# Maxima subtracted by fp32 matmuls from a repeated column, and 32-column tiles in one cross attention, in a four-layer decoder

## The chip, the cores and the metric

One Trainium2 chip, all eight cores, each with one of the eight sequences of the batch and the same program; no core speaks with another. The metric is the device time of the slowest core, in microseconds.

## The reference, cut to what matters

Four pre-norm layers on x of shape (8, 128, 256), 16 heads throughout, and a fixed context of the same shape. The outer structure is

```python
x = x + L0_attn(norm(x));  x = x + L0_xattn(norm(x), ctx);  x = x + L0_ffn(norm(x))
x = x + L1_attn(norm(x));  x = x + L1_xattn(norm(x), ctx);  x = x + L1_ffn(norm(x))
x = x + L2_attn(norm(x));  x = x + L2_xattn(norm(x), ctx);  x = x + L2_ffn(norm(x))
x = x + L3_attn(norm(x));  x = x + L3_xattn(ctx, ctx, norm(x));  x = x + L3_ffn(norm(x))
```

Four attentions use softmax over 128 keys with head dimension 16: layer 1's (causal), layer 1's cross attention (queries, keys, values and output projection through weights; x, the query weight, its output o and the output weight rounded to int8 steps), layer 2's (rotary positions) and layer 3's (ALiBi and a window mask). For each head

```python
attn = softmax(q @ k.T * scale + mask)      # exp(s - max) / sum(exp(s - max))
out  = attn @ v
```

Layer 1's feed-forward quantises its three weights (256 x 1024 each) and its activations in blocks of 32 to a common power of two ("MX"); layer 3's feed-forward rounds its three weights to -1, 0 and 1.

## The kernel before, in words

One core holds the whole of its sequence: 128 tokens on 128 partitions, 256 features in the free dimension. Everything lies in SBUF; the weights come by DMA on the SP queue in the order in which they are wanted. Each engine has one program written out by hand (`tensor_program` L263, `scalar_program` L881, `vector_program` L1097, `gpsimd_program` L1579, `sync_program` L1662), and each executes strictly in its order. They meet only by semaphores: `inc(key)` counts up when an instruction ends, `at(key)` is the count to wait for. There is no planner: where a piece of side work stands in an engine's program is where it was written.

A stage goes like this. DVE takes mean and variance of the new x from PSUM (`norm`, L1098), POOL makes the power -0.5 (`rstd_of`, L1580), DVE writes h, PE turns h (`features`, L282), ACT copies the turned halves to `hT` (`hT_copy`, L882), PE projects, DVE and ACT copy q, k and v, PE makes scores, and so on to `down` (L335), which adds the residual and, behind fillers, the projection.

**An attention** (`scores` L474, `softmax_values` L489, `maxima` L1201, `exps` L947, `normalise` L1207). PE makes the scores twice: queries on partitions in banks 0 to 3, from which DVE takes the maximum over the keys (four reduces of four heads each, negated, into 16 columns of `ng`), and keys on partitions in banks 4 to 7, from which the exponentials are taken. So the maxima, one a query, must be subtracted along the free dimension of banks 4 to 7. For this PE turns the 16 columns (L493), ACT rounds them to fp32r (`max_hi`, L908), DVE takes the rest (`max_lo`, L1137), and PE adds both to each head with one fp32r matmul against a selecting table, `pick` (L499). ACT then takes the exponentials of four heads at a time, and PE weighs the values: in layers 1, 2 and 3 with 32-column tiles, the values of a head as stationary operand and E as the moving one, with a second matmul against ones for the sums. Layer 1's cross attention weighs the other way round: E (128 x 128) is stationary and 17 columns (16 values and a one) move (L526), so that its output o has tokens on partitions.

**Fillers** (`warm`, L276) are matmuls of 512 columns whose result nobody reads; the tables `FILL`, `FILL_MAXIMA`, `FILL_EXP` and `FILL_DOWN` (L257 to L260) say how many stand ahead of which wait.

**Weight pieces.** The three MX weights of layer 1's feed-forward are made ready in 12 pieces of 512 columns, beside layers 0 and 1. `mx_blocks(n)` (DVE, L1289) takes the block maxima of weight n into the buffer `mxb`; `mx_weight(i)` (DVE, L1308) makes four operations; `mx_weight(i)` (POOL, L1592) adds and subtracts to round; `mx_weight(i)` (PE, L665) turns the piece and ACT (L994) copies it. DVE's piece i waits for POOL's piece i - 2, POOL's for PE's turn of i - 2 (two buffers). Before, the pieces stand as follows on DVE: 0 to 3 in layer 0, 4 and 5 after layer 1's norm, 6 before its maxima, 7 after them, 8 before the cross attention's maxima, 9 and 10 after them, 11 in the feed-forward. `q8_weight(n)` (L1239) rounds the cross attention's query and output weights to int8 steps, `ternary(n)` (L1471) layer 3's weights; `conv_diagonal` (L1442) adds a diagonal to 16 tables of layer 3's long convolution, between layer 2's maxima and `normalise`.

**ACT's tables.** Exp and Silu are of different tables. The program has no loads written in; each stands immediately ahead of the first instruction that wants another table.

## Time and profile before

| | us |
|---|---|
| three timed runs | 282.17, 282.37, 284.34 |
| median | 282.37 |
| span of the profiled execution, first to last instruction, slowest core | 278.3 |
| median less span | 4.07 |
| PE, DVE, ACT, POOL busy | 236.8, 159.4, 68.1, 63.5 |

The timed run holds what lies around the span (the start of the program and its end) as well. Busy time of PE includes the fillers (173 matmuls of 426 ns, 49.8 us together), so it is no sign of work that has to be done. In a timeline, a row merges instructions of one line that follow one another; its duration is from the first start to the last end, its count is behind the x, and the bracket says how long the engine had stood idle and for whom. A plain fp32 matmul appears as two records, an fp32r one or a turn as one. The chain is that of waits, from the last instruction backwards.

### The profile page before, as it was taken

Reading aid. Unit: us, or ns where it says so; the run is one execution under the profiler, and the core shown is the slowest. Engines: PE = TensorE matmul, PEld = TensorE weight load, DVE = VectorE, ACT = ScalarE, POOL = GpSimd, SP = SyncE. Lnnn points to the kernel's source line nnn. Section 1 sums busy time; section 2 is a strip of 40 time slices with the busy share of each in tenths; the row PEclk is TensorE's granted clock in tenths of the full one; section 3 lists DMA queues with packets and bytes.
Section 4 is the critical chain, followed back from the end, with each engine's and each line's share of the span. In section 5 each row is a group of like instructions: output and inputs, shape, how many; then the busy total and the mean of one; then the engine's idle time right before and its main releaser. Section 6 shows DMA issues by size and latency. Waiting matters only on the chain.

```text
span 278.3 us, 4458 instructions; the slowest of 8 cores (275.4 to 278.3 us)
## 1 busy us (share of the span) xinstructions
PE 236.8 (85%) x1880; PEld 176.0 (63%) x1880; DVE 159.4 (57%) x332; ACT 68.1 (24%) x144; POOL 63.5 (23%) x63
## 2 busy tenths in 40 slices
PE   5985999999986968897564798999999999599786
PEld 3852745669664645684221386889999976384365
DVE  2569508882879846863569548732091741844812
ACT  2162425052221331303040104032132103030030
POOL 5010000728085043063033320000013400000600
PEclk9797557999999998955967899999999999959999
DMA  6899997099460019500000000060000000000000
GB/s 110 276 266 337 323 337 248 1 288 315 184 266 0 2 26 221 189 2 0 1 0 1 0 2 2 0 228 0 2 0 2 1 0 2 0 2 0 0 2 19
DMA packets 7674, 25.46 MB, mean 91 GB/s; under 512 B 1747, under 2 KB 5075, under 8 KB 6245
## 3 DMA queue, kind: packets, MB, share of 16 engines
q1 hardware_dynamic: 7654, 25.17, 28.7%
q8 instruction: 15, 0.25, 0.4%
q14 instruction: 5, 0.04, 0.1%
HBM read 25.04 MB, written 0.13 MB: 90 GB/s over the span
## 4 chain that ended last, share of the span: by engine, by line
PE 58%; DVE 16%; issue 13%; POOL 7%; ACT 2%; DMA 2%; SPq 0%; POOLq 0%; DVEq 0%; ACTq 0%
PE bank L267 55%; DVE ng L1204 3%; POOL mxw L1588 2%; POOL mxq L1590 2%; DVE ng L1163 2%; DMA w<-in_w 2%; POOL E L1575 2%; DVE h L1108 1%; DVE mxw L1319 1%; POOL rstd L1583 1%; PE bank L672 1%; ACT hT L885 1%; DVE stats L1100 1%; DVE mxw L1317 1%; DVE mxw L1324 1%
## 5 line engine op out<-in xcount | busy, mean ns | idle before, releaser
L267 PE MATMUL bank<-identb 128*128 128x512 bf16 x173 | 49.8, 426 | 1.5 <-DVE ng L1204 1.5
L1588 POOL TENSOR_TENSOR mxw<-mxw 128x512 f32<-128x512 f32 x13 | 22.1, 1701 | 75.8 <-DVE mxw L1324 62.0
L267 PEld LDWEIGHTS bank<-identb 128*128 128x128 bf16 x173 | 17.1, 106 | 21.6 <-issue 7.2
L1583 POOL TENSOR_TENSOR rstd<-ve,mhalf 128x1 f32<-128x1 f32 x12 | 6.6, 550 | 99.2 <-DVE ve L1104 99.2
L267 PE MATMUL bank<-hT,w 128*128 128x128 f32 x172 | 22.5, 291 | 3.1 <-ACT hT L885 1.8
L267 PEld LDWEIGHTS bank<-hT,w 128*128 128x128 f32 x172 | 21.3, 204 | 4.6 <-issue 2.3
L267 PE MATMUL bank<-nm,pick 64*128 64x128 f32 (+1 forms) x96 | 17.9, 337 | 3.9 <-DVE nm L1139 3.2
L885 ACT COPY hT<-bank 128x128 f32<-128x128 f32 x22 | 4.8, 269 | 63.8 <-PE bank L288 63.8
L267 PEld LDWEIGHTS bank<-nm,pick 64*128 64x128 f32 x96 | 15.1, 234 | 7.5 <-DVE nm L1139 5.2
L1204 DVE TENSOR_REDUCE ng<-bank 128x4 f32<-128x512 f32 x16 | 9.9, 681 | 10.5 <-PE bank L267 10.5
L1590 POOL TENSOR_TENSOR mxq<-mxw 128x512 bf16<-128x512 f32 x12 | 15.6, 1300 | 0.9
L1163 DVE TENSOR_REDUCE ng<-bank 128x2 f32<-128x512 f32 x16 | 10.1, 682 | 4.8 <-PE bank L267 4.8
L1100 DVE BATCH_NORM_STATS2 stats<-bank 128x6 f32<-128x256 f32 x8 | 3.5, 432 | 16.4 <-PE bank L267 16.4
L267 PE MATMUL bank<-w1x,w2f 128*128 128x128 f32 x112 | 12.7, 275 | 0.0
L267 PEld LDWEIGHTS bank<-w1x,w2f 128*128 128x128 f32 x112 | 12.6, 192 | 0.0
L672 PE MATMUL bank<-identb,mxq 128*128 128x128 bf16 x48 | 5.2, 247 | 7.3 <-POOL mxq L1590 6.0
L267 PEld LDWEIGHTS bank<-mxraw 128*128 128x128 f32 x96 | 11.1, 192 | 0.1
L267 PE MATMUL bank<-mxraw 128*128 128x64 f32 x96 | 11.0, 273 | 0.0
L944 ACT ACTIVATE w2f<-bank 128x512 f32<-128x512 f32 x16 | 8.6, 608 | 9.7 <-PE bank L267 9.7
L1319 DVE TENSOR_TENSOR mxw<-mxraw,mxb 128x512 f32<-128x512 f32 x12 | 10.3, 862 | 0.0
L950 ACT ACTIVATE E<-bank 128x512 f32<-128x512 f32 x16 | 8.6, 602 | 5.7 <-PE bank L267 5.6
L1648 POOL TENSOR_TENSOR E<-E,w1x 128x512 f32<-128x512 f32 (+1 forms) x4 | 4.5, 1133 | 23.5 <-ACT E L988 23.5
(255 smaller groups left out, 434.7 us busy)
## 6 DMA issues: line engine op xcount, KB each, us to landing
w2f<-in_w2f SPq DMA_DIRECT2D x1, 4104.0 KB, 19.6
mxraw<-in_mx SPq DMA_DIRECT2D x3, 1024.0 KB, 20.0
w0f<-in_w0f SPq DMA_DIRECT2D x3, 1024.0 KB, 14.5
w<-in_t SPq DMA_DIRECT2D x3, 768.0 KB, 7.1
w<-in_w SPq DMA_DIRECT2D x1, 2048.0 KB, 28.3
w0f<-in_w2f SPq DMA_DIRECT2D x1, 2048.0 KB, 10.1
mxraw<-in_ssm SPq DMA_DIRECT2D x1, 2048.0 KB, 14.7
w<-in_w SPq DMA_DIRECT2D x4, 256.0 KB, 5.2
```

The source lines that it names most:

```text
L267: return e.matmul(out, lhsT, rhs, start=start, stop=stop, skip_group_check=True)
L672: i_ = e.transpose(bb[:, to:to + 128], mxq[i % 2][:, q * 128:q * 128 + 128], identb[:, :])
L885: e.copy(hT[:, c, :], psum[4 * c][:, 0:128]).then_inc(*inc("hT", L, c))
L944: e.activation(E0[:, u % 2, hd:hd + 2, :], psum[EXPB[u][r]][:, :].rearrange("p (c t) -> p c t", c=2), ACT.Exp, scale=8 ** -0.5).then_inc(* ...
L950: e.activation(E[:, r * 512:r * 512 + 512], psum[4 + r][:, :], ACT.Exp, scale=0.25).then_inc(*inc("exp", L, r))
L1100: e.bn_stats(stats[:, :], src).then_inc(*inc("stats", L))
L1163: e.tensor_reduce(ng[:, o_:o_ + 2], psum[MAXB[g][r]][:, :].rearrange("p (c s) -> p c s", c=2), AX, ALU.max, negate=True).then_inc(*inc("ne ...
L1204: e.tensor_reduce(ng[:, 4 * r:4 * r + 4], psum[r][:, :].rearrange("p (c w) -> p c w", c=4), AX, ALU.max, negate=True).then_inc(*inc("negma ...
L1319: e.tensor_tensor(u3, s3, hi, ALU.min).then_inc(*inc("mxu", *key, 1))
L1583: e.tensor_tensor(rstd[:, :], ve[:, :], mhalf[:, :], ALU.pow).then_inc(*inc("rstd", L))
L1588: e.tensor_tensor(u, u, c, ALU.add).then_inc(*inc("mxp", *key))
L1590: e.tensor_tensor(dst, u, c, ALU.subtract).then_inc(*inc("mxo", *key))
```

## The change

Eight things are changed.

1. `softmax_values` has no turn, no split and no `pick` matmul. After each of the four reduces PE subtracts these four heads with plain fp32 matmuls: the stationary operand is the head's column of `ng`, repeated 128 times, the moving one the identity. `max_hi` and `max_lo` go, and so do the fillers ahead of the turn and after the subtractions (4 or 5, 2 and 2 in each attention).
2. Layer 1's cross attention weighs in 32-column tiles: values and a one (16 + 1 of 32 columns, buffer `v32x`) are stationary, E moves. DVE copies one half of the result to SBUF, ACT the other, PE turns four times, and DVE divides in two products instead of one.
3. `ready(func)` loads ACT's table ahead, by a dummy activation of one column: Silu before layer 0's feed-forward, Exp before layer 1, Silu and Exp around layer 1's feed-forward, Silu in layer 2's, Silu after layer 3's attention.
4. Fillers: `FILL["L1x"]` 10 to 5, `FILL_DOWN["L1x"]` 8 to 4, those before layer 1's feed-forward 10 to 8.
5. Weight pieces on DVE: 4 before layer 1's norm, 5 and 6 after it, 7 and 8 before the cross attention's maxima, 9 after its output is rounded, 10 and 11 in the feed-forward. POOL, PE and ACT follow: POOL does 4 before layer 1's power, 5 and 6 before the cross attention's, 7 and 8 before the feed-forward's, 9 to 11 behind it.
6. Block maxima: those of the second weight stand between the two gates of layer 0's feed-forward, those of the third before layer 1's maxima; two buffers `mxb` in place of one.
7. In the cross attention PE and ACT do the output weight (`q8_weight(1)`) before the pieces, not after.
8. `ternary(1)` stands before layer 3's maxima, not after.

```diff
@@ tables
-        FILL = {"L0x": 4, "L0F": 8, "L1": 7, "L1x": 10, ...
-        FILL_MAXIMA = {"L0x": 4, "L1": 5, "L1x": 4, "L2": 4, "L3": 5}
+        FILL = {"L0x": 4, "L0F": 8, "L1": 7, "L1x": 5, ...
+        FILL_MAXIMA = {"L0x": 4}
-        FILL_DOWN = {"L1": 7, "L1x": 8, "L2": 7, "L3": 7, "L3x": 16}
+        FILL_DOWN = {"L1": 7, "L1x": 4, "L2": 7, "L3": 7, "L3x": 16}
@@ PE, softmax_values
-                bk = take(0, "maxlo", L)
-                warm(bk, FILL_MAXIMA[L])
-                w.wait_ge(*at("negmax", L, 3))
-                e.transpose(bk[0:16, 0:128], ng[:, 0:16], ident[:, :]).then_inc(*inc("maxT", L))
-                warm(take(1, *(("oT", L, 0) if L in ATTENTION else ("o", L))), 2)
-                w.wait_ge(*at("maxlo", L))
                 for r in range(4):
+                    w.wait_ge(*at("negmax", L, r))
                     for c in range(4):
                         j = 4 * r + c
-                        i = mm(psum[4 + r][:, c * 128:c * 128 + 128], pick[:, j * 128:j * 128 + 128], nm[:, 0:128],
+                        i = mm(psum[4 + r][:, c * 128:c * 128 + 128], ng[:, j:j + 1].broadcast_to([128, 128]), ident[:, :],
                                stop=c == 3)
                     i.then_inc(*inc("cols", L, r))
-                warm(psum[1], FILL_EXP)
...
-                            i = mm(bk[:, hd * 17:hd * 17 + 17], E[:, j * 128:j * 128 + 128], v17x[:, hd * 17:hd * 17 + 17],
-                                   start=r + c == 0, stop=True)
-                    i.then_inc(*inc("pv", L))
+                            i = mm(bk[32 * c:32 * c + 32, b * 128:b * 128 + 128], v32x[:, 32 * hd:32 * hd + 32],
+                                   E[:, j * 128:j * 128 + 128], start=b == 0, stop=b == 1)
+                        if b:
+                            i.then_inc(*inc("pv", L, a))
+                    bk = take(3, "o", L)
+                    for r in range(4):
+                        w.wait_ge(*at("u", L, r // 2))
+                        i = e.transpose(bk[:, r * 128:r * 128 + 128], gated[:, r * 128:r * 128 + 128], ident[:, :])
+                    i.then_inc(*inc("turned", L))
@@ PE, l1f
-                mx_weight(11)
+                for i in range(9, 12):
+                    mx_weight(i)
@@ ACT
-                max_hi(L)
                 exps(L)
+                if L == "L1x":
+                    w.wait_ge(*at("pv", L, 1))
+                    e.copy(gated[:, 256:512], psum[2][:, 0:256]).then_inc(*inc("u", L, 1, sem="act_u"))
...
+            def ready(func):
+                w.wait_ge(*at("mhalf"))
+                e.activation(junk[:, :], mhalf[:, :], func)
...
             v_copy("L1x", 6)
+            ready(ACT.Silu)
             for i in range(2):
                 mx_weight(i)
             hT_copy("L0F")
@@ DVE
-            for half in range(2):
-                gate(half, ("silu0", half), ("gate0", half, 1), 5 + 2 * half, 512, ("gated0", half))
+            gate(0, ("silu0", 0), ("gate0", 0, 1), 5, 512, ("gated0", 0))
             mx_blocks(1)
+            gate(1, ("silu0", 1), ("gate0", 1, 1), 7, 512, ("gated0", 1))
+            mx_weight(4)
             norm_sum("L1")
-            for i in range(4, 6):
+            for i in range(5, 7):
                 mx_weight(i)
             k_copy("L1", 2)
-            mx_weight(6)
+            mx_blocks(2)
             maxima("L1")
-            max_lo("L1")
             q8_weight(0)
-            mx_weight(7)
             normalise("L1")
...
-            mx_blocks(2)
-            mx_weight(8)
+            for i in range(7, 9):
+                mx_weight(i)
             maxima("L1x")
-            max_lo("L1x")
             q8_weight(1)
-            for i in range(9, 11):
-                mx_weight(i)
             normalise_l1x()
...
             q8(o[:, :], "o")
+            mx_weight(9)
             norm_sum("L1F")
             w.wait_ge(*at("norm", "L1F"))
-            w.wait_ge(*at("mxo", "w", 2, 2))
+            w.wait_ge(*at("mxo", "w", 2, 0))
             mx(h[:, :], 8, 3, 7.5, ("h",), 0)
             mx_out(gq[:, 0:256], 0, 8, ("h",))
-            mx_weight(11)
+            w.wait_ge(*at("mxo", "h"))
+            for i in range(10, 12):
+                mx_weight(i)
...
             k_copy("L3", 2, 128)
+            ternary(1)
             maxima("L3")
-            ternary(1)
-            max_lo("L3")
             ternary(2)
@@ POOL
-            w.wait_ge(*at("l0xkz", 1))
-            e.memset(v17x, 1.0).then_inc(*inc("ones", "L1x"))
+            w.wait_ge(*at("l0xvz"))
+            e.memset(v32x, 1.0).then_inc(*inc("ones", "L1x"))
...
-            for i in range(2, 4):
+            for i in range(2, 5):
                 mx_weight(i)
             rstd_of("L1")
-            for i in range(4, 8):
+            for i in range(5, 7):
                 mx_weight(i)
             rstd_of("L1x")
-            for i in range(8, 11):
+            for i in range(7, 9):
                 mx_weight(i)
             rstd_of("L1F")
-            mx_weight(11)
+            for i in range(9, 12):
+                mx_weight(i)
```

## Rows read from the trace of the kernel before

**Rows 1.** The cores, then the page: clock in 40 slices, the chain's shares.

```profile
core 3: 278.3 us, clock 0.896
...
PEclk9797557999999998955967899999999999959999
...
PE 58%; DVE 16%; issue 13%; POOL 7%; ACT 2%; DMA 2%; SPq 0%; POOLq 0%; DVEq 0%; ACTq 0%
```

**Rows 2.** Timeline, 84 to 103 us: start, duration, engine, instruction, count, idle time before it.

```profile
86.45 2.47 DVE L1204 TENSOR_REDUCE ng<-bank 128x4 f32<-128x512 f32 x4
...
89.58 0.28 DVE L1139 TENSOR_TENSOR nm<-bank,nm 16x128 fp32r<-16x128 f32 x1 [0.66 <-ACT nm L910]
...
89.91 2.00 PE L267 MATMUL bank<-nm,pick 64*128 64x128 f32 x16 [0.23 <-DVE nm L1139]
...
90.86 2.07 ACT L950 ACTIVATE E<-bank 128x512 f32<-128x512 f32 x4
...
92.38 1.96 PE L267 MATMUL bank<-E,tables 128*32 128x128 f32 x64
...
97.04 1.03 PE L267 MATMUL bank<-w,oT 128*128 128x256 f32 x4
...
98.10 0.43 DVE L1100 BATCH_NORM_STATS2 stats<-bank 128x6 f32<-128x256 f32 x1 [1.17 <-PE bank L267]
...
100.94 0.55 POOL L1583 TENSOR_TENSOR rstd<-ve,mhalf 128x1 f32<-128x1 f32 x1
```

**Rows 3.** Timeline, 103 to 140 us, layer 1's cross attention.

```profile
103.33 0.35 DVE L1237 TENSOR_SCALAR q8t<-q8t,q8s 128x256 f32<-128x256 f32 x1
...
106.68 0.52 PE L288 MATMUL bank<-ident,q8t 128*128 128x128 f32 x2
...
107.54 2.02 PE L267 MATMUL bank<-hT,wqT 128*128 128x128 f32 x16 [0.34 <-ACT hT L885]
...
111.49 2.48 DVE L1204 TENSOR_REDUCE ng<-bank 128x4 f32<-128x512 f32 x4 [2.51 <-PE bank L267]
...
117.47 6.85 PE L267 MATMUL bank<-w,E 128*128 128x17 f32 x32
...
124.65 0.42 DVE L1221 TENSOR_TENSOR o<-bank,rec 128x256 f32<-128x256 f32 x1
...
134.09 0.43 DVE L1100 BATCH_NORM_STATS2 stats<-bank 128x6 f32<-128x256 f32 x1 [6.50 <-PE bank L267]
```

**Rows 4.** Timeline, 222 to 278 us, layer 3's attention.

```profile
237.79 2.48 DVE L1204 TENSOR_REDUCE ng<-bank 128x4 f32<-128x512 f32 x4 [6.28 <-PE bank L267]
...
243.56 3.67 PE L267 MATMUL bank<-nm,pick 64*128 64x128 f32 x16 [2.52 <-DVE nm L1139]
...
248.13 3.00 PE L267 MATMUL bank<-E,tables 128*32 128x128 f32 x64
...
254.89 0.43 DVE L1100 BATCH_NORM_STATS2 stats<-bank 128x6 f32<-128x256 f32 x1 [2.29 <-PE bank L267]
```

**Rows 5.** Timeline, 43 to 75 us, layer 0's feed-forward.

```profile
60.97 0.43 ACT L885 COPY hT<-bank 128x128 f32<-128x128 f32 x2 [0.93 <-PE bank L288]
...
61.42 1.28 ACT L988 ACT_TABLE_LOAD   x1
...
62.71 0.68 DVE L1324 TENSOR_TENSOR mxw<-mxw,mxb 128x512 f32<-128x512 f32 x1
...
67.17 1.27 POOL L1590 TENSOR_TENSOR mxq<-mxw 128x512 bf16<-128x512 f32 x1
```

**Rows 6.** Timeline, 139 to 172 us, layer 1's feed-forward.

```profile
139.31 0.42 DVE L1317 TENSOR_SCALAR mxw<-mxraw 128x512 int32<-128x512 int32 x1
...
140.85 0.68 DVE L1324 TENSOR_TENSOR mxw<-mxw,mxb 128x512 f32<-128x512 f32 x1
...
144.39 0.69 DVE L1263 TENSOR_REDUCE mxs<-gated 128x16 f32<-128x512 f32 x1 [1.61 <-POOL mxq L1590]
...
149.80 1.24 DVE L1269 TENSOR_SCALAR mxl<-mxs 128x16 f32<-128x16 f32 x1
```

70 lines of the change are left out of this document (38 added, 32 removed).

## The prediction

> **What bounds the kernel now.** I read the cores first, then the chain of waits, then one timeline per stage. The page's first line has all eight cores within 2.9 us of each other, so the slowest, core 3, stands for all. Its span is 278.3 us [rows 1]; the median of the three runs is 282.37, so 4.07 us lie around the span, and I add them again at the end. No single engine bounds the kernel. PE carries 58% of the chain and DVE 16%, with hand-overs to ACT and POOL between them [rows 1]: within a stage each engine waits for the one before it. A removed instruction is therefore worth what it takes off a stage's last wait. Of the granted clock, two dips matter here, two slices at half near 118 to 132 us and one at 243 to 250 us [rows 1]; both lie in an attention that the change rewrites. I go stage by stage, and call T0 the start of an attention's first maximum reduce.
>
> **The attention's chain.** In layer 1 the four reduces start at 86.45. After the last of them PE turns 16 columns, ACT and DVE split them in two (DVE ends at 89.86), PE subtracts by 16 one-record matmuls in 2.00 us, two fillers follow, and weighing takes 1.96, ending at 94.34 [rows 2]. That is T0 + 7.9. In the new form nothing is turned or split, and PE subtracts the first four heads after the first reduce. Each subtraction is now a plain fp32 matmul, which the trace records twice. Nothing in the trace loads a stationary operand from one repeated column. The nearest row is a projection of the same form: 16 records in 2.02 us, of which some 0.17 is the last one's tail, so 0.116 a record and 0.232 for two [rows 3]. Sixteen cost 16 x 0.232 = 3.7 us, where they cost 2.0. PE can begin at T0 + 0.8: the first reduce lasts 0.6 to 0.7 and the second half of the scores ends about there. Four heads take PE 0.93 us and DVE 0.6, so PE never waits for DVE again. Subtracting ends at T0 + 4.5, exponentials of the first three groups run beside it, and weighing ends at T0 + 4.5 + 2.0 = T0 + 6.5. **Gain 1.4 us** where weighing is unchanged. Bounds for a record: 0.10 (then 0.5 us more gain) to the 0.229 that a subtraction record took at half clock, 3.67 / 16 [rows 4] (then 3.6 us less). I take 0.116, the row of the same form; the matmuls follow the scores without a gap, so the missing fillers should not cost the clock here.
>
> **Layer 0's feed-forward, the tables.** Each table load is followed by a dummy activation of about 0.2 us. The one for Silu is put ahead of two piece copies of ACT and the copies of the turned features. There ACT was idle 0.93 us before its feature copy [rows 5]; the load takes 1.28 [rows 5], the activation 0.2, so the gate matmuls start 0.6 later, and the old load ran beside these matmuls, for whose product Silu then still waited. **Loss 0.6.** The others lie where ACT is idle for longer, and where they leave the path (before layer 3's last Silu) PE's own gate matmuls end later than Silu's product is wanted: nothing. The Trainium skill ("ScalarE: Activation LUTs", What ACT_TABLE_LOAD costs) adds a drain of about 1.38 us to the 1.28 us load; here no drain shows: layer 1's first Exp, at 90.86, has no idle time between it and its load [rows 2]. With the drain this loss would be about 2.0.
>
> **Layer 1, moved pieces.** The fifth weight piece is now quantised before layer 1's norm. DVE has room, since the block maxima of the second weight move between the gates, but POOL then works on that piece until about 0.7 us after the norm wants its power: **loss 0.7**. DVE then has two pieces, the key copy and the 3.3 us of block maxima of the third weight, ahead of the maxima, where it had three pieces; T0 comes at 86.6, against 86.45. The old run lost PE's start of the scores to POOL, this one loses DVE's. Weighing ends at 86.6 + 6.5 = 93.1 against 94.34, and the seven fillers ahead of the down projection keep the distance of 2.7 to it [rows 2]: **layer 1 ends 1.25 earlier**, both losses included.
>
> **From layer 1 to its cross attention.** POOL's power for the norm starts at 100.94 although the statistics were there from 98.10 + 0.85, because POOL was at piece 7, which had waited for PE [rows 2]. That piece moves behind the norm: **gain 2.0**. The quantised features are ready at 103.68, but PE reaches their turning at 106.68, behind bias matmuls and ten fillers at half clock [rows 3]. With five fillers, at full clock since PE no longer waits for POOL's last piece, PE arrives 0.4 after the features: **gain 2.6**.
>
> **The cross attention's weighing.** Before, 32 records of 17 columns against E as stationary took 6.85 us (0.214 each, half clock), and o stands at 125.07, T0 + 13.6 [rows 3]. Now E moves past 32-column tiles. That is the shape of layer 1's weighing without its ones part: 64 records there take 1.96 [rows 2], so 32 take 1.0. The last exponential ends at T0 + 5.4, its tiles at T0 + 5.8. Then a copy of 0.4 on each of DVE and ACT, DVE's starting at about T0 + 6.0 because it first ends the weight's int8 rounding, four turns of one record, 0.6, a reciprocal of 0.3 and two products of 0.3: o at T0 + 7.9. **Gain 5.7.** From o to the statistics of the next norm the old run took 9.0 us, with PE waiting for POOL's pieces in a row and eight fillers at half clock. Now only two pieces, done by POOL before, stand there; the int8 rounding of o takes 2.2, the turn, copy, bias and projection 2.7: 4.9. **Gain 4.1.** With the above, this norm starts 1.25 + 4.6 + 9.8 = 15.65 us earlier.
>
> **Layer 1's feed-forward pays.** Three pieces are now finished there instead of one. (a) POOL's two operations on piece 9 run beside DVE's quantising of h. Where POOL works, a DVE operation that reads SBUF is held up to POOL's end: 1.24 us for one on 16 columns [rows 6]. I price it at 1.2 for one chain. (b) Piece 10 costs DVE another 2.2, the stretch that piece 11 takes from 139.3 to 141.5 [rows 6]. (c) After two pieces in a row POOL ends 5.05 us behind DVE (63.39 to 68.44) [rows 5], after one some 2.8 (141.53 to just before 144.39, where DVE has waited for it) [rows 6]: 2.3. **Loss 5.7**, with bounds 2 (POOL gets in between) and 7.5 (held twice). The Trainium skill ("SBUF — State Buffer", SBUF: two separate sides) has the pair as an exclusive lock for the whole instruction, with a DVE operation blocked that has two SBUF inputs or a two-port mode; by it the second POOL operation holds DVE as well, and (a) would be up to 2.4.
>
> **Layer 2.** DVE adds the diagonal after the maxima and then normalises; its start moves up by the wait and subtraction removed, 0.66 + 0.28 [rows 2]. PE's 1.4 are hidden behind DVE: **gain 0.9**.
>
> **Layer 3.** DVE was idle 6.28 us before the maxima, then quantised a ternary weight before its split, so that PE stood 2.5 us, fell to half clock, subtracted in 3.67 and weighed in 3.00; statistics at 254.89, T0 + 17.1 [rows 4]. The weight (3 us) now fits the idle stretch, T0 stays, and weighing ends at T0 + 6.5. The other weight ends at T0 + 5.5 beside it. Down follows 2.7 later, statistics 1.05 after that: T0 + 10.25. **Gain 6.85.** Other stages are not changed.
>
> **Sum:** 15.65 - 5.7 + 0.9 + 6.85 = 17.7 off the span: 260.6, with 4.07 around it 264.7 us. Against the median that is 6.3% less. Gains of PE in layer 1 that depend on clock (the five fillers, features, projection) are the least certain part.
>
> **The rivals.** *A, the cross attention stays at half clock* (fewer fillers, as it was before): fillers 1.1, projection 1.8, scores 1.0, subtraction 3.6, tiles and turns 1.0 late, 8.5 in all: 273 us. For it speaks that this stretch had the longest dip; against it that the cause seen there, PE waiting for POOL and for the ACT copies, goes. *B, layer 1's feed-forward hides its pieces* because DVE's gaps let POOL in: 5.7 less, 259 us. Against it speaks how far POOL falls behind after two pieces [rows 5]. *C, the repeated column is dearer to load*, say 0.05 more a record: 128 records, 6.4 us, 271 us. No row excludes it. *D, slower:* subtraction at half clock in all four attentions, because its fillers are gone. Place: the 16 matmuls after the scores. Price: 128 records x 0.113 = 14.5, and weighing 1.0 more in three of them, 17.6 in all, and A's projection and fillers on top, 2.9: 285 us. It decides where a record costs over 0.116 + 17.7 / 128 = 0.254, or half clock also spreads to the projections. Against it: PE's busy stretch from the scores on is longer than before. *E, no effect within 1%*: the moved pieces eat the gain in layer 1 and the idle of layer 3 is filled otherwise; 282 us.
>
> **Numbers.** Forecast 0.60, A 0.11, B 0.12, C 0.09, D 0.05, E 0.03. Faster by over 1% 0.92, within 1% 0.03, slower 0.05; 1% is about what a measurement of this kernel tells from no change. The range goes from B's 259 to 272.5, where A begins.
>
> **Signs.** Right: the subtractions in 3.7 to 3.9 us with 32 records an attention, starting during the reduces; weighing in the cross attention near 1 us, o near T0 + 8; POOL free when layer 1's second norm wants it; no half-clock slice in layer 3; layer 1's feed-forward 5 to 6 us longer from its statistics to the next. Wrong: a record well over 0.12 us at full clock, a dip where the 17-column records stood, or statistics of layer 3's down projection later than T0 + 11.

## The result and the profile after

The kernel after takes 263.58 us (median of four runs, 261.96 to 264.05), the kernel before 283.28 us beside it. The ratio is 0.929, with a 95% interval of 0.925 to 0.934. Forecast were 264.7 us and a range of 259.0 to 272.5. The profiled execution took 263.33 us. In some executions the cores of a part of the chip run at a lower granted clock and take some per cent longer; such executions and such cores are left out of every comparison below.

From the list of cores and the page of after (the clock in 40 slices, the chain's shares):

```profile
core 6: 261.5 us, clock 0.902
```

```profile
PEclk9886557799999799999557699999999999999999
...
PE 51%; DVE 18%; issue 15%; POOL 8%; ACT 3%; DMA 3%; SPq 1%; POOLq 0%; DVEq 0%; ACTq 0%
```

These answer to [rows 1]: the span is 16.8 us shorter, the dip of layer 3 has gone. The one near 130 us is another: before it lay in the cross attention, now it lies in layer 1's feed-forward. The chain runs less through PE and more through DVE and POOL. A stage below is the time from one norm's statistics to those of the next. From layer 1's cross attention on it repeats within 0.03 us from core to core where the clock does the same (before's layer 3 within 0.16), so its differences can be read to a tenth of a us, also where whole runs spread more. The stages ahead of that are less alike: layer 1's attention took 23.97 to 24.21 us on seven cores of after and 22.62 on the eighth. The values are those of most cores; the forecast of each stage is put together from the terms of the prediction, the delay by POOL's piece counted in layer 1:

```
stage                        before   after  change  forecast
layer 0 FFN                   15.67   15.67    0.0     +0.6
layer 1 attention             24.76   24.1    -0.7     -1.85
layer 1 cross attention       35.98   20.84  -15.1    -14.4
layer 1 FFN                   22.61   29.27   +6.7     +5.7
layer 2 attention             21.92   20.85   -1.1     -0.9
layer 2 cross, layer 2 FFN    48.36   48.36    0.0      0
layer 3 attention             27.8    21.12   -6.7     -6.85
sum of the changes                           -16.9    -17.7
```

Two of these values hold a fall of the clock that one core of after escapes: 22.62 us in layer 1 (core 5) and 27.75 in its feed-forward (core 0, whose cross attention took 22.47 in turn). And on the slowest core layer 0's feed-forward took 16.15 us before and 16.62 after, of which more below.

Layer 1's attention, timeline of core 6, the slowest (start, duration, engine, instruction, count, idle time before it):

```profile
73.64 0.43 DVE L1113 BATCH_NORM_STATS2 stats<-bank 128x6 f32<-128x256 f32 x1 [1.30 <-PE bank L269]
73.83 1.27 POOL L1599 TENSOR_TENSOR mxq<-mxw 128x512 bf16<-128x512 f32 x1
...
84.25 1.30 DVE L1315 TENSOR_SCALAR mxb<-mxb 128x64 f32<-128x64 f32 x1
...
85.81 2.48 DVE L1211 TENSOR_REDUCE ng<-bank 128x4 f32<-128x512 f32 x4
86.55 5.46 PE L269 MATMUL bank<-ident,ng 128*128 128x128 f32 x32 [1.51 <-DVE ng L1211]
...
91.93 1.95 PE L269 MATMUL bank<-E,tables 128*32 128x128 f32 x64
...
97.66 0.43 DVE L1113 BATCH_NORM_STATS2 stats<-bank 128x6 f32<-128x256 f32 x1 [2.10 <-PE bank L269]
```

Against [rows 2]: nothing is turned or split any more, and the subtraction starts 0.74 us after the first reduce; but the 32 records take 5.46 us, not 3.7 (5.20 to 5.46 on seven cores, 3.84 on the eighth). PE had stood 1.51 us before them. The weighing ends 8.1 us after the first reduce's start, where it was 7.9. The cross attention:

```profile
98.57 0.55 POOL L1592 TENSOR_TENSOR rstd<-ve,mhalf 128x1 f32<-128x1 f32 x1 [13.06 <-DVE ve L1117]
...
100.97 0.35 DVE L1249 TENSOR_SCALAR q8t<-q8t,q8s 128x256 f32<-128x256 f32 x1
...
101.46 0.38 PE L290 MATMUL bank<-ident,q8t 128*128 128x128 f32 x2
...
106.13 2.49 DVE L1211 TENSOR_REDUCE ng<-bank 128x4 f32<-128x512 f32 x4 [0.53 <-PE bank L269]
...
106.94 3.84 PE L269 MATMUL bank<-ident,ng 128*128 128x128 f32 x32
...
110.71 1.19 PE L269 MATMUL bank<-E,w 128*32 128x128 f32 x32
...
113.21 0.49 DVE L1233 TENSOR_TENSOR o<-bank,rec 128x128 f32<-128x128 f32 x2
...
118.50 0.43 DVE L1113 BATCH_NORM_STATS2 stats<-bank 128x6 f32<-128x256 f32 x1 [1.04 <-PE bank L269]
```

The power for the norm now starts 0.91 us after the statistics at 97.66, where [rows 2] have 2.84. Against [rows 3]: PE turns the features 0.14 us after they are ready, where it was 3.0 late; the tiles take 1.19 us for the 17 columns' 6.85; o ends 7.57 us after the first reduce's start (13.58 before); from there to the statistics are 4.80 us (9.02 before).

Layer 1's feed-forward, where 6.7 us are given back:

```profile
121.27 1.27 POOL L1599 TENSOR_TENSOR mxq<-mxw 128x512 bf16<-128x512 f32 x1
121.34 1.24 DVE L1281 TENSOR_SCALAR mxl<-mxs 128x8 f32<-128x8 f32 x1
...
125.82 3.60 PE L269 MATMUL bank<-mxT,E 128*128 128x512 bf16 x8 [0.47 <-ACT E L1049]
...
127.42 1.75 DVE L1331 TENSOR_TENSOR mxw<-mxraw,mxb 128x512 f32<-128x512 f32 x1
...
129.09 1.75 DVE L1333 SCALAR_TENSOR_TENSOR mxw<-mxw,mxb 128x512 f32<-128x512 f32 x1
...
130.76 0.68 DVE L1336 TENSOR_TENSOR mxw<-mxw,mxb 128x512 f32<-128x512 f32 x1
...
132.93 1.26 POOL L1599 TENSOR_TENSOR mxq<-mxw 128x512 bf16<-128x512 f32 x1
134.29 0.69 DVE L1275 TENSOR_REDUCE mxs<-gated 128x16 f32<-128x512 f32 x1 [2.25 <-POOL mxq L1599]
...
145.82 1.91 PE L269 MATMUL bank<-mxT,E 128*128 128x256 bf16 x8
...
147.77 0.43 DVE L1113 BATCH_NORM_STATS2 stats<-bank 128x6 f32<-128x256 f32 x1 [2.65 <-PE bank L269]
```

Against [rows 6]: the small operation of 1.24 us now stands ahead of the gates as well; DVE's reduce of the gated product waits for POOL's last piece 15.8 us after the statistics, where it was 144.39 less 134.09, 10.3 us. DVE's last piece ends at 131.44, 2.85 us before that reduce, as it did before (141.53 and 144.39); but this piece now takes 4.36 us where it took 2.22, because two of its operations meet POOL and last 1.75 each. The last eight matmuls run at half clock; on core 0 they keep the full one:

```profile
145.72 1.04 PE L269 MATMUL bank<-mxT,E 128*128 128x256 bf16 x8
```

Layer 3, to be read against [rows 4]:

```profile
221.44 1.01 DVE L1486 TENSOR_SCALAR w<-w,tc 128x1536 f32<-128x1536 f32 x1
...
227.80 2.48 DVE L1211 TENSOR_REDUCE ng<-bank 128x4 f32<-128x512 f32 x4 [3.36 <-PE bank L269]
...
228.61 3.84 PE L269 MATMUL bank<-ident,ng 128*128 128x128 f32 x32
...
232.38 1.95 PE L269 MATMUL bank<-E,tables 128*32 128x128 f32 x64
...
238.10 0.43 DVE L1113 BATCH_NORM_STATS2 stats<-bank 128x6 f32<-128x256 f32 x1 [2.10 <-PE bank L269]
```

The ternary weight lies in the idle stretch, which has shrunk from 6.28 to 3.36 us, and the statistics come 10.30 us after the first reduce's start.

### The profile page after: what moved, and what is told of

It reads as the page before. It is cut to its first block, busy times and chain, and to the rows that moved or that the text cites. A ratio compares the mean times of both kernels' runs of the same rounds, so it can differ in the third digit from the quotient of the medians.

```text
span 261.5 us, 4494 instructions; the slowest of 8 cores (255.6 to 261.5 us)
## 1 busy us (share of the span) xinstructions
PE 225.9 (86%) x1899; PEld 173.0 (66%) x1899; DVE 160.1 (61%) x330; ACT 69.1 (26%) x147; POOL 64.0 (24%) x63
## 4 chain that ended last, share of the span: by engine, by line
PE 51%; DVE 18%; issue 15%; POOL 8%; ACT 3%; DMA 3%; SPq 1%; POOLq 0%; DVEq 0%; ACTq 0%
PE bank L269 50%; POOL mxw L1597 3%; DMA w<-in_w0x 3%; POOL mxq L1599 2%; POOL E L1584 2%; DVE h L1121 1%; DVE mxw L1331 1%; POOL rstd L1592 1%; SPq L1674 1%; DVE mxw L1336 1%; DVE ng L1170 1%; DVE x L1310 1%; DVE mxb L1310 1%; ACT hT L889 1%; DVE gated L1341 1%
## 5 line engine op out<-in xcount | busy, mean ns | idle before, releaser
L269 PE MATMUL bank<-identb 128*128 128x512 bf16 x128 | 35.3, 417 | 0.0
L269 PEld LDWEIGHTS bank<-identb 128*128 128x128 bf16 x128 | 12.8, 105 | 15.3 <-issue 4.7
L269 PE MATMUL bank<-hT,w 128*128 128x128 f32 x172 | 20.9, 278 | 2.1 <-ACT hT L889 2.1
L269 PEld LDWEIGHTS bank<-hT,w 128*128 128x128 f32 x172 | 19.7, 192 | 3.6 <-issue 2.4
L269 PE MATMUL bank<-ident,ng 128*128 128x128 f32 x128 | 17.0, 296 | 1.5 <-DVE ng L1211 1.5
L269 PEld LDWEIGHTS bank<-ident,ng 128*128 128x128 f32 x128 | 16.2, 208 | 2.1 <-DVE ng L1211 1.7
L954 ACT ACTIVATE E<-bank 128x512 f32<-128x512 f32 x16 | 9.6, 598 | 20.4 <-PE bank L269 20.4
L994 ACT ACTIVATE E<-bank 128x512 f32<-128x512 f32 (+1 forms) x8 | 4.6, 571 | 18.7 <-PE bank L269 18.7
## 6 DMA issues: line engine op xcount, KB each, us to landing
mxraw<-in_mx SPq DMA_DIRECT2D x3, 1024.0 KB, 17.5
```

Of the source, the lines that this page charges most:

```text
L269: return e.matmul(out, lhsT, rhs, start=start, stop=stop, skip_group_check=True)
L954: e.activation(E[:, r * 512:r * 512 + 512], psum[4 + r][:, :], ACT.Exp, scale=0.25).then_inc(*inc("exp", L, r))
```

## The experiments

Each is compared by its stages in one profiled execution. The whole times that count, with those of the kernel before beside them:

```
run                        from     us                              before beside it
e1 weight back             after    265.12 to 266.27 (four)         284.81
e2 weight first            before   277.97                          284.81
e3 subtraction only        before   274.9, 276.07, 278.02           284.81
e4 tiles only              before   284.56                          284.81
e5 fillers in scores       after    263.68, 264.26                  283.2 to 285.47
e6 Silu load late          after    263.53 to 264.28 (four)         283.2 to 285.47
e7 pieces spread           after    259.2 to 260.38 (three)         283.2 to 285.47
e8 seventeen columns       after    265.14 to 267.21 (five)         283.2 to 285.47
e9 fillers before gates    e7       260.81                          280.63 to 282.0
e10 fillers back           after    267.06                          280.63 to 282.0
e11 POOL waits             after    265.42, 266.08                  280.63 to 282.0
e12 e7, e5 and more        e7       257.38                          281.13 to 284.53
```

Where one execution counts, its time alone gives no verdict.

**Layer 3: which part gave the gain?** The first two move one ternary weight, the third puts the new subtraction alone into the kernel before; there the two fillers behind the subtraction stay.

```
e1, kernel after:               e2, kernel before:
-            ternary(1)         +            ternary(1)
             maxima("L3")                    maxima("L3")
+            ternary(1)         -            ternary(1)
             ternary(2)                      max_lo("L3")
e3, kernel before:
-                e.transpose(bk[0:16, 0:128], ng[:, 0:16], ident[:, :])...
-                        i = mm(..., pick[:, j * 128:j * 128 + 128], nm[:, 0:128],
+                    w.wait_ge(*at("negmax", L, r))
+                        i = mm(..., ng[:, j:j + 1].broadcast_to([128, 128]), ident[:, :],
```

> The kernel after, with the ternary rounding of the first of layer 3's two weights behind the maxima again. Theory (what counted was that PE's subtraction stood behind a DVE operation queued after the rounding, and that operation is gone): DVE ends both roundings 6.0 us after the maxima, 3.0 later than now, normalises later, and layer 3's down statistics come 1.8 us later than in the kernel after; subtraction stays at 3.8 us. Rival (the rounding's place itself gave the gain, by keeping PE busy): the subtraction falls back towards 7 us for 32 records at half clock and the statistics come 5 to 7 us later.

> The kernel before, with only that rounding moved ahead of layer 3's maxima; turn, split and selecting matmuls stay. Theory: the 2.5 us stand and the half clock of layer 3 go, its statistics come at T0 + 11.6 in place of T0 + 17.1: 5.5 us less, ratio 0.981. Rival (the gain of layer 3 is the fp32 subtraction's): under 1 us less, ratio 0.997 to 1.

> The kernel before, with only the fp32 subtraction from the repeated column in the four attentions (turn, split and the fillers ahead of them go; weighing, pieces, tables and other fillers stay). Theory: 1.4 us in layer 1, 0.9 in layer 2, 1.4 in the cross attention, and some 5 in layer 3 because nothing on PE waits behind the roundings: 8 to 9 us less, ratio 0.970. Rival (32 records cost what they gain in chain, or half clock comes where fillers went): layers 1 and 2 within 0.5 us of before, or slower, and only layer 3's 5 us: ratio 0.982 or more.

Layer 3 took 22.31 us in e1 (1.2 more than after's 21.12), 24.10 in e2 (3.7 less than before's 27.8) and again 22.31 in e3 (5.5 less). Read on cores 4 to 7, that is under the 1.8 expected of e1 and the 5.5 of e2, and far from the rivals of both. So the new subtraction alone brings 5.5 of the 6.7 us and the weight's place alone 3.7; together they overlap, because either one removes PE's wait of 2.5 us behind the weight and with it the half clock of the subtraction. The 1.2 us that the weight costs in e1 and e3 are DVE's: both roundings then stand between the maxima and `normalise`. Two rows of PE in e2, then two in e3, show the weighing:

```profile
239.12 2.00 PE L267 MATMUL bank<-nm,pick 64*128 64x128 f32 x16 [0.23 <-DVE nm L1139]
...
242.02 3.14 PE L267 MATMUL bank<-E,tables 128*32 128x128 f32 x64
```

```profile
235.79 3.84 PE L267 MATMUL bank<-ident,ng 128*128 128x128 f32 x32
...
239.99 1.96 PE L267 MATMUL bank<-E,tables 128*32 128x128 f32 x64
```

With the old subtraction the weighing still fell to half clock; with the new one it did not. Over all stages e3 was 6.9 us shorter than before (layer 1 by 1.0, layer 2 by 0.9, layer 3 by 5.5; the cross attention was 0.4 longer, layer 1's FFN 0.2). Layers 1 to 3 are near what was expected; the 1.4 us of the cross attention are missed. There o came 9.8 us after the first reduce, 3.8 earlier than before, and the stage still was no shorter: PE then waited 2.93 and 2.02 us for POOL's pieces 9 and 10, and the first reduce itself came 1.5 us later in the stage. So the pieces set the end of that stage as long as they stood there. Some 10 of the 16.9 us come with the rest of the change: tiles, fillers and pieces.

**The 32-column tiles, alone and taken back.** e4 puts the tiles into the kernel before, e8 takes them out of the kernel after.

```
e4, kernel before (e8: the reverse, kernel after):
-                            i = mm(bk[:, hd * 17:hd * 17 + 17], E[:, ...], v17x[:, hd * 17:hd * 17 + 17],
+                            i = mm(bk[32 * c:32 * c + 32, ...], v32x[:, 32 * hd:32 * hd + 32], E[:, ...],
+                        i = e.transpose(bk[:, ...], gated[:, r * 128:r * 128 + 128], ident[:, :])
```

> The kernel before, with only the 32-column weighing of layer 1's cross attention; pieces 9 and 10 stay behind its maxima. Theory: PE's 6.85 us become about 1.2, but DVE's two pieces end at 121.7 and POOL's at 127.4 as before, so o comes 1 to 1.5 us earlier and the next norm at most 1.5: ratio 0.995 to 1. The moved pieces are what turns the tiles into time. Rival (the tiles are worth their 5.7 us alone): ratio 0.980.

> The kernel after, with the cross attention's weighing in 17 columns from a streamed V back in place of the 32-column tiles; all else stays. Theory (with the pieces gone from this place, the tiles are worth what the weighing's longer matmuls cost): the 64 matmuls take 7 to 7.5 us at the full clock and not 1.19 a group behind the exponentials, o comes 4 to 6 us later, and the stage grows from 20.8 to 25 to 27 us; the run is 268 to 270 us. Rival (the exponentials set the end of the weighing anyway): stage longer by under 1.5 us.

In e4 the cross attention went from 35.98 to 35.5 us, layer 1's FFN from 22.61 to 24.13 and layer 3 from 27.8 to 26.4, 0.4 less in all; next to nothing is gained in the stage that was edited. o came 12.1 us after the first reduce in place of 13.6, as expected, but from there to the statistics it took 10.0 us in place of 9.0: DVE's copy stood behind its two pieces and PE waited for POOL's. The feed-forward's 1.5 us are a down projection at half clock (1.91 us for 1.04). In e8 the cross attention went from 20.84 to 24.53 us, layer 1's FFN from 29.27 to 27.97 (its down projection kept the full clock, 1.04 us for 1.91), 2.4 more in all, with a fall of the clock in both kernels, here behind o and there in the down projection. The expectation of e8 was too large, and this is why (PE, core 1):

```profile
108.25 3.96 PE L269 MATMUL bank<-w,E 128*128 128x17 f32 x32
...
114.71 1.91 PE L269 MATMUL bank<-identb 128*128 128x512 bf16 x4
```

The expectation counts 64 matmuls; there are 32. At full clock the 17-column records take 0.124 us each and not the 0.214 of [rows 3], so o came 1.6 us later than in after (9.19 us after the first reduce), not 4 to 6. Another 2.1 us were lost behind o, where PE fell to half clock: four fillers take 1.91 us, and 1.03 in after. Of the 6.0 us by which the change brings o nearer to the maxima, then, the tiles hold 1.6, and 2.9 (6.85 less 3.96) is what the old form lost to the clock alone; the rest is the shorter subtraction's.

**Layer 1: why does the subtraction take 5.46 us?** e5 puts seven fillers between the halves of the scores.

```
                 for k in range(2):
+                    if L == "L1" and k:
+                        bk = take(4, "exp", L, 0)
+                        warm(bk, 7)
+                        mm(bk[:, :].rearrange("p (h s) -> p h s", h=4), identb[:, :],
+                           mask[1].unsqueeze(1).broadcast_to([128, 4, 128]), start=True)
...
-                seed("L1", (4, 1, 2, 3, 0))
+                seed("L1", (1, 2, 3, 0))
```

The mask that stood in bank 4 is written behind the fillers, since they use that bank.

> The kernel after, with seven more filler matmuls in bank 4 between the two halves of layer 1's scores. In the profile of after TensorE has no work for 1.51 us ahead of layer 1's subtraction, and 32 matmuls of that subtraction then take 5.46 us where the same 32 take 3.84 us in the cross attention, layer 2 and layer 3. Theory (the idle time let the clock fall, and the fillers hold it): the 32 matmuls take 3.84 us, layer 1's stage (norm statistics to norm statistics) falls from 24.1 to about 22.5 us, and the run is 1.6 us shorter. Rival (the clock falls whatever TensorE does just then, or falls a stage later instead): the stage is shorter and a later one longer by as much, sum 0 within 0.5 us. Second rival (the fillers only delay the scores): 0.5 us slower.

All eight cores subtract at full clock; this is core 0:

```profile
82.91 1.69 PE L269 MATMUL bank<-identb 128*128 128x512 bf16 x7
...
85.85 3.84 PE L269 MATMUL bank<-ident,ng 128*128 128x128 f32 x32
```

The stage fell by 1.05 us, to 23.07, on three cores (the others had 22.36 to 23.15), not 1.6: the fillers put the second half of the scores, and with it the subtraction, 0.46 us later. On two of the cores the clock fell a stage later instead (their cross attention subtracted in 5.46 us and took 22.47), as the first rival says, and then not in the feed-forward's down projection (27.75 us for 29.26); on six it did not fall in the attentions. Each core of e5 has one fall in layer 1's three stages, where seven of after's have two. The run's time did not show the gain: the profiled execution took 263.68 us, since its slowest core had 17.63 us in layer 0's FFN and 40.61 in layer 2's. In after itself one core of eight, with the same idle time of 1.52 us, subtracted in 3.84 and had 22.62 us for the stage: the fillers remove the fall here, but idle time alone doesn't decide it.

**Layer 0: the table's load.**

```
-            ready(ACT.Silu)
             for i in range(2):
                 mx_weight(i)
             hT_copy("L0F")
```

> The kernel after, without the Silu table loaded ahead in layer 0's FFN, so that ScalarE loads it at its first use there, as in the kernel before. By the prediction the load ahead costs 0.6 us in that stage: then layer 0's FFN falls from 15.67 to 15.1 us. By what the trace of after shows (the stage took 15.67 us in both kernels; GpSimd's piece 3 is what the residual's half waits for) nothing changes: within 0.2 us in that stage and in the run.

The stage stayed at 15.67 us on the two cores whose clock did not fall in it (the others had 16.57 to 17.27, their down projection took 4.4 us for 3.62). Like cores show where the 0.6 went. In after (core 4) PE's gates wait 0.93 us for ACT's features, in e6 0.51; but then:

```profile
55.45 7.38 PE L269 MATMUL bank<-hT,w0f 128*128 128x128 f32 x64 [0.93 <-ACT hT L889]
...
63.42 0.40 PE L675 MATMUL bank<-identb,mxq 128*128 128x128 bf16 x4 [0.38 <-POOL mxq L1599]
```

```profile
58.84 7.38 PE L269 MATMUL bank<-hT,w0f 128*128 128x128 f32 x64 [0.51 <-ACT hT L889]
...
67.23 0.40 PE L675 MATMUL bank<-identb,mxq 128*128 128x128 bf16 x4 [0.78 <-POOL mxq L1598]
```

The gates are 0.42 late in after (first fence), and the wait for POOL's piece 3, behind them and ahead of the residual, is 0.40 shorter. The second fence is e6's core 0, which comes later in time as a whole. On these cores the loss is real and hidden. On the slowest core of after, core 6, it isn't. PE reaches the gates later in the stage there (4.82 us after the statistics, on core 4 3.33), finds piece 3 ready and waits for nothing behind them:

```profile
61.84 7.38 PE L269 MATMUL bank<-hT,w0f 128*128 128x128 f32 x64 [0.97 <-ACT hT L889]
...
69.06 0.61 PE L675 MATMUL bank<-identb,mxq 128*128 128x128 bf16 x8
```

The slowest core of before (core 3) has the same order, the gates 4.34 us after the statistics and the stage 16.15 us; after has 16.62. Both values return in other runs: 16.15 on cores 5 and 7 of e2, without the load ahead, and 16.62 on four cores of e11, with it. So the load ahead costs 0.47 us on cores 1 and 6, and nothing on the other six. e6 has no core that comes late and keeps its clock, so it does not test this.

**Layer 1's FFN: can the 6.7 us be had back?** e7 spreads the pieces. VectorE does piece 7 in layer 1, 8 and 9 ahead of the cross maxima, 10 behind o, 11 in the FFN; GpSimd takes 5 to 7, 8 and 9, 10 and 11. So one piece leaves the FFN, and layer 1 gets one more. Two things change with it: layer 1 has two fillers fewer, and the first half of the gated product is quantised without a wait for piece 11.

```
             q8_weight(0)
+            mx_weight(7)
             normalise("L1")
...
-            for i in range(7, 9):
+            for i in range(8, 10):
                 mx_weight(i)
             maxima("L1x")
...
-            mx_weight(9)
+            mx_weight(10)
             norm_sum("L1F")
...
-            for i in range(10, 12):
-                mx_weight(i)
+            mx_weight(11)
...
-                if half == 0:
-                    w.wait_ge(*at("mxo", "w", 2, 3))
-                mx(gated[:, half * 512:half * 512 + 512], 16, 3, 7.5, ("i", half), 1 + half)
+                w.wait_ge(*at("mxo", "w", 2, 2 + half))
+                mx(gated[:, half * 512:half * 512 + 512], 16, 3, 7.5, ("i", half), 2 - half)
```

> The kernel after, with the pieces of the prepared weights placed otherwise: piece 7 on VectorE in layer 1 and its GpSimd part beside 5 and 6, pieces 8 and 9 ahead of the cross attention's maxima and on GpSimd ahead of layer 1's FFN's norm, piece 10 behind the cross attention's o, and only piece 11 left in layer 1's FFN. Theory (layer 1's FFN is longer by 6.7 us because pieces 9, 10 and 11 and GpSimd's chain behind them stand on its path, and the other places have room): layer 1's FFN falls from 29.3 to 23 to 25 us, the others stay within 0.5 us, and the run is 4 to 6 us shorter, 257.5 to 259.5 us. Rival (the pieces cost the same 1.5 to 2 us wherever they stand): layer 1, the cross attention and the FFN sum to the same 74.2 us within 1 us.

Layer 1's FFN took 22.87 us on four cores and 24.37 on the others, whose down projection ran at half clock. Like with like, that is 4.9 less than after at either level (27.75 and 29.27). Layer 1 took 21.9 to 23.9 us (25.3 on one core), the cross attention 20.84 (22.47 on three cores, where the clock fell). The ratio to before is 0.914 (0.905 to 0.924). The stage is where it was expected, the run just above its range. DVE's reduce of the gated product now starts 10.0 us after the statistics, 5.8 earlier: 2.25 of it is the wait for POOL's last piece, which no longer stands there, and the rest DVE's one piece fewer and its two held operations. No run separates the moved piece from the moved wait. In layer 1 the added piece costs nothing that can be seen: 23.9 us on cores 1 and 2, against 24.0 to 24.2 on like cores of after, with two fillers fewer.

**The clock in the FFN.** e9 is e7 with 24 fillers for the 8 ahead of the turning of h.

```
-                warm(bk, 8)
+                warm(bk, 24)
                 w.wait_ge(*at("mxo", "h"))
```

> The kernel with the pieces spread (e7), with 24 filler matmuls instead of 8 ahead of the turning of layer 1's FFN's h. In e7, as in after, TensorE stands 4.77 us there and the eight gate and up matmuls then take 3.59 us at the lower clock. Theory (the idle time lets the clock fall): the 24 fillers take 5.5 us and end before h is ready, the eight matmuls take 1.8 us, and the stage is 0.9 to 1.8 us shorter (22.9 and 24.4 us in e7, by the core), the run 0.9 to 1.8 us. Rival (the clock falls elsewhere instead, in the down projection or in layer 2): the stage gains, a later one loses as much. Second rival (the gate's product is not what the stage waits for): matmuls faster, the stage the same within 0.3 us.

On core 2 the gates ran at full clock, and nothing followed from it:

```profile
115.43 5.34 PE L269 MATMUL bank<-identb 128*128 128x512 bf16 x24
...
122.84 1.90 PE L269 MATMUL bank<-mxT,E 128*128 128x512 bf16 x8 [0.47 <-ACT E L1050]
```

The first product of the gates starts 8.6 us after the statistics, in e7 9.3 (124.56 less 115.25). The stage was 22.66 us for 22.87 all the same. 0.5 of the 0.7 is in this row of DVE, an operation on 16 columns that took 0.17 in e7 and now begins while POOL works (in e7 the one before it was held, 0.70 for 0.17):

```profile
125.79 1.26 POOL L1599 TENSOR_TENSOR mxq<-mxw 128x512 bf16<-128x512 f32 x1
125.87 1.22 DVE L1281 TENSOR_SCALAR mxl<-mxs 128x16 f32<-128x16 f32 x1
```

On core 3 the clock fell during the gates in spite of the fillers (3.23 us), and again in the down projection; its stage was 24.40, as in e7 with that fall. So the second rival holds, with a cause that it didn't name: on core 2, the one core at full clock, most of what the clock gives is lost to POOL.

**The cross attention's fillers.** e10 is after with ten and eight of them instead of five and four.

> The kernel after, with the cross attention's fillers as they were before: ten instead of five ahead of its feature turning, eight instead of four ahead of its down projection. The prediction gave 2.6 us of gain to the first and part of 4.1 us to the second, both at half clock. Theory from after's trace (full clock there, 0.236 us a filler): the first costs 1.2 us less the 0.3 us by which TensorE is early, the second 0.9 us: stage from 20.84 to 22.3 to 22.9 us. Rival (only POOL's pieces made TensorE late, and the fillers fit into its waits): 20.84 us within 0.3.

The stage took 22.78 us on four cores, 1.94 more, inside what was expected: fillers are on the path there, nine of them at 0.22 us each. The features are turned 1.08 us later from the statistics than in after. So of the forecast's 2.6 for this place 1.1 are the five fillers at full clock; the rest is what the lower clock of the kernel before added and that PE no longer waits for POOL's pieces first, which no run separates.

**The 1.24 us of a small operation.** e11 is after with GpSimd waiting for h's bounds.

```
             rstd_of("L1F")
+            w.wait_ge(*at("mxu", "h", 3))
```

> The kernel after, with GpSimd waiting until VectorE has bounded and scaled layer 1's FFN's h before it starts piece 9. Theory (a VectorE operation that begins while GpSimd works is held to the end of GpSimd's): the operation on 8 columns that took 1.24 us takes 0.17, h's quantised form and the gate matmuls come 1.07 us earlier from the norm's statistics; the pieces come up to 3.6 us later on GpSimd and run beside VectorE's pieces 10 and 11, so the stage of 29.27 us ends between 1.1 us earlier and 1 us later. Rival (that operation is long for another reason, its place behind the reduce): it stays at 1.2 us.

Now the operation takes 0.17 us, and the hold falls on the one that meets POOL later (core 0):

```profile
118.80 0.17 DVE L1281 TENSOR_SCALAR mxl<-mxs 128x8 f32<-128x8 f32 x1
...
120.45 1.50 POOL L1597 TENSOR_TENSOR mxw<-mxw 128x512 f32<-128x512 f32 x1 [3.01 <-DVE mxw L1291]
120.87 1.37 DVE L1299 TENSOR_TENSOR gq<-mxw 128x256 bf16<-128x256 f32 x1
...
122.03 1.33 POOL L1599 TENSOR_TENSOR mxq<-mxw 128x512 bf16<-128x512 f32 x1
122.27 1.37 DVE L1329 TENSOR_SCALAR mxw<-mxraw 128x512 int32<-128x512 int32 x1
...
143.46 1.04 PE L269 MATMUL bank<-mxT,E 128*128 128x256 bf16 x8
```

So the hold belongs to the overlap with POOL and not to the operation. h's turning came 6.3 us after the statistics (6.5 in after), because its last operation was held instead. The stage was 28.55 us on six cores and 30.07 on two. It looks like 0.7 less than after's 29.27, but the six had their down projection at full clock, as the row shows, and after's 29.27 did not. Like with like it is 0.8 longer at either level (28.55 for 27.75, 30.07 for 29.27), inside what was expected, and the run was no faster. To delay POOL gains nothing here.

**All that helped, together.** e12 is e7 with e5's fillers and with 12 and 8 fillers for 6 and 6 ahead of the two last turnings of the FFN.

> The kernel with the pieces spread (e7), with the seven fillers of e5 between the halves of layer 1's scores, and with 12 and 8 filler matmuls instead of 6 and 6 ahead of the two turnings of layer 1's FFN's product. Theory (the two gains belong to different stages and add up): layer 1 falls by the 1.05 us of e5, layer 1's FFN stays between 22.9 and 24.4 us and is nearer the first where the down projection keeps the clock, the run takes 257.5 to 259.5 us, against 260.2 in e7 and 263.6 in after. Rival (fillers only move the fall of the clock to the next stage): the same as e7, 260 to 261 us.

All eight cores now take 22.6 to 22.8 us in layer 1, 20.85 in the cross attention and 22.87 in the FFN; all subtract in 3.84 us. The gates alone are still at the lower clock (3.39 us on the slowest core), the down projection behind them isn't (1.04). The list of cores, and the page's clock:

```profile
core 3: 255.6 us, clock 0.946
```

```profile
PEclk9998555799999999999889999999999999999999
```

The execution that counts took 257.38 us, where those of before beside it took 281.13 to 284.53: about 9% less, and 6 us less than after. One execution gives no interval; the stages, alike on eight cores, are what this rests on. The time is 0.1 us below the expected range. What is gained on e7 is that no core pays a fall in the stages of layer 1: from layer 0's FFN to layer 1's, e7's best core took 82.2 us and its worst 87.2, here all eight took 82.2 to 83.0. The rival's moved fall is seen on none.

## Why the prediction was right, and where it was not

Direction, size and most terms were right, the size in part by luck. Two falls of the clock that the sum does not have, in layer 1 and in the down projection of its feed-forward, cost about 1.5 us each; by the cores that escaped one or the other, the rest gained some 2 us more than summed (19.9 for 17.7 with neither fall, an estimate from 22.62 and 27.75). That the median is only 1.1 us under the forecast owes something to two errors of opposite sign: the stages gained 0.8 us less than summed (16.9 for 17.7; the span is 261.5 for 260.6), and what lies around the span was 1.8 us in after's profiled execution (263.33 less 261.5) where the forecast took over before's 4.07. In every execution whose cores are listed, of every kernel here, a run is 1.75 to 1.93 us longer than its longest core. So 4.07 was no fixed cost: a median had been set against the span of another execution, and by these runs some 2.2 us of it were the spread between executions.

- **A record of the repeated column:** 0.116 us assumed, (3.84 - 0.17) / 32 = 0.115 measured in three attentions. C falls. D's half clock was seen in one attention of four, and for a part of it: 1.6 us (5.46 less 3.84) of the 3.6 that D gives an attention (whose 17.6 in all is 17.5 by its own terms). E falls with the result, 7% less.
- **Layer 1 ends 1.25 us earlier: missed by 1.2.** The sentence that the matmuls follow the scores without a gap is the step that failed, and with it weighing at T0 + 6.5, which ended at T0 + 8.1. The maxima were not late: they came 12.2 us after the stage's statistics, 13.1 before. But PE's scores ended at 85.03 and the first maxima were there at 86.5, so PE stood 1.51 us, and the subtraction ran mostly at half clock, 5.46 us for 3.7. 1.1 us of the standing is DVE's small bound operation, 1.30 us at 84.25 beside POOL for about 0.2. e5 gives 1.05 us back with fillers, and core 5, whose clock stayed, has 2.1 less than before for the 1.85 forecast. The delay by POOL's piece was there as forecast (the power starts 1.41 us after the statistics on core 6, 0.5 more than the 0.91 of the next norm, and 0.7 more on core 4).
- **From layer 1 to its cross attention:** the wait for POOL 1.93 (forecast 2.0), the fillers and the features 2.85 (2.6). Right, and e10 finds 1.1 of the latter in the number of fillers.
- **The weighing:** 6.0 us (5.7), o at 7.57 after the first reduce (7.9); o to statistics 4.2 (4.1). The sum is right, the cause is misplaced: it set the 17 columns' 6.85 us at half clock against tiles at full clock. By e8 the tiles hold 1.6 us of it, and 2.1 of what follows o, of which the feed-forward gives 1.3 back. A, which has the stage at half clock, was seen on one core of eight and in part: 22.47 us for 20.84.
- **Layer 1's FFN pays: +6.7 for +5.7.** DVE's reduce of the gated product starts 5.5 us later from the statistics than before. (a) is 1.2, as forecast (DVE comes to its first piece 6.43 us after the statistics, 5.22 before), (b) 2.15 for 2.2. (c) has the right number, 2.1 for 2.3, by the wrong mechanism: POOL ends no further behind DVE than before, 2.85 us; it is DVE that takes 4.36 us for its last piece in place of 2.22, held twice while POOL works on the piece before. The term that was missed is the down projection at half clock, 1.91 us for 1.04, with the turns and the residual ahead of it, 1.5 us in all; on core 0, without it, the stage is 5.1 longer. Rival B, that the pieces hide, is false where they were put; with e7's order the stage is within 0.3 us of before's, one piece and one wait moved.
- **The Silu table: forecast 0.6, measured 0.47 on two cores, the slowest among them, and 0 on six.** That the gates start later is right (0.42 to 0.48). That the stage's end follows them is true where PE comes late, as in the rows of core 3 that the forecast was read from; on the six cores it follows POOL's piece 3, and the step failed. The Trainium skill ("ScalarE: Activation LUTs", What ACT_TABLE_LOAD costs) adds a drain to the load; here the next instruction follows the load's 1.28 us with 0.01 us between (58.90 to 60.19; in before the load ahead of layer 1's first Exp starts at 89.56 and the Exp at 90.86), so the loss of 2.0 by it is not seen.
- **Exclusive lock:** the Trainium skill ("SBUF — State Buffer", SBUF: two separate sides) has a GpSimd operation and a VectorE operation with two SBUF inputs or in a two-port mode lock each other out for a whole instruction. e9 and e11 agree in so far as the held operation changes with the moment at which POOL works. By it (a) could have been 2.4; before h's turning only one operation was held, for 1.24 us. Not every operation is: a reduce that began at 120.58, while POOL worked from 119.93 to 121.20, took 0.42 us, as it did where POOL was idle (136.17 in before).
- **Layer 3:** 10.30 after the first reduce, forecast 10.25. That the weight's new place brings it is true only in part: e3 has 5.5 of the 6.7 without it.
- **Layer 2:** 1.07 for 0.9.

What stays open: why one core of eight kept the clock in layer 1 after the same idle time, and why the clock falls on some cores in the cross attention and on others in the FFN. The order of the pieces was not tried by itself in the kernel before, nor with fewer fillers, so its share of the 16.9 us is only what is left.

## What to carry to other kernels

When a matmul is replaced, price the old one at the clock that it will have once the waits around it are gone: the 17 columns seemed to cost 6.85 us and cost 3.96. Work that leaves a crowded stage should go where another engine's matmuls cover it, and not to the next stage with a chain of its own: one piece taken out of the feed-forward, with one wait, gave 4.9 us, and its like added to layer 1's attention cost nothing that could be seen. Before a gain of 1 us is put down to an edit, see on which cores a step of 1.5 us from the clock stands in the stage: e11 seemed 0.7 shorter and was 0.8 longer. Of two edits that aim at one wait, undo and do each alone, since either may have most of the gain.

## What was not expected of the hardware

From layer 1's cross attention on, the length of a stage repeats within 0.03 us on the eight cores of after, save for steps of 1.5 to 1.6 us where TensorE's granted clock fell from the 2.4 to the 1.2 GHz level: 20.84 or 22.47 us in the cross attention, 27.75 or 29.27 in the FFN. In after, a core had 20.84 and 29.27 or, on one core, 22.47 and 27.75: the same sum within 0.11, as if the fall came at the one place or the other. It is no rule: in e7 three cores had both (22.47 and 24.37), and in e12 it came at neither. An operation of VectorE on 8 columns took 0.17 us, or 1.24 while GpSimd worked on 512.
